# First attention: which engine splits the exponentials and the row maxima, and from which memory

### What is the reference?

```python
def _L1_attn_ref(x, Wq, bq, Wk, bk, Wv, bv, Wo, bo):
    q, k, v = ...                      # (x @ W.T + b), 32 heads, 16 channels each
    scores = jnp.einsum('bhqd,bhkd->bhqk', q, k) / math.sqrt(hd)
    scores = jnp.where(causal, scores, -jnp.inf)
    att = jax.nn.softmax(scores, axis=-1)
    out = jnp.einsum('bhqk,bhkd->bhqd', att, v)
    return out.transpose(0, 2, 1, 3).reshape(b, l, d) @ Wo.T + bo
...
x = x + _L1_attn_ref(_layernorm(x, axis=-1), L1_attn_Wq, L1_attn_bq, ...)
```

### Which lines change?

Blocks 1 and 3 (128 and 256 queries) keep their exponential in PSUM: ACT writes it over the scores, and DVE copies the upper part from there and subtracts it there. Scores of the block two later then wait for that lower part instead of the exponential. The upper parts of blocks 5 and 7 (384 and 512 queries) go from DVE to ACT. The maxima are turned unsplit, one step earlier; ACT takes the upper part and DVE the lower from the turned bank, in two tiles that two DMAs bring to the queries. The maximum of a long row is continued from its first part instead of merged by an operation of its own. The normalisation at the end of a set of heads keeps its sum in PSUM.

```diff
-DVE_LO = (1, 3)
+IN_PSUM = (1, 3)
...
-    if p == 2 and 0 <= n + 1 < H1:
+    if p == 1 and 0 <= n + 1 < H1:
         yield "x", n + 1
...
     def wait_hi(eng, s):
-        eng.wait_ge(sem(f"a1_hi_{('act', 'dve')[p % 2]}"), h * HT + p // 2 + 1)
+        if s % TT in IN_PSUM:
+            eng.wait_ge(sem("a1_hi_dve"), att1_share(s, True))
+        else:
+            eng.wait_ge(sem("a1_hi_act"), att1_share(s, False))
...
# ACT
                 def exponent(s):
-                    if s >= 4:
+                    in_psum = s % TT in IN_PSUM
+                    if s >= 4 and not in_psum and (s - 4) % TT not in IN_PSUM:
                         wait_lo(act, s - 4)
                     act.wait_ge(sem("a1_st"), s + 1)
-                    nc.scalar.activation(m.p[s % 4][:, att1_cols(s)], att1_scores(s), ACT.Exp, ...)
+                    to = att1_scores(s) if in_psum else m.p[s % 4][:, att1_cols(s)]
+                    nc.scalar.activation(to, att1_scores(s), ACT.Exp, ...)
...
-                    nc.scalar.activation(m.xrow[h % 2][:, :], ring_bank(key)[0:2 * TT, 0:P], ACT.Copy).then_inc(ring_freed(key), 1)
+                    nc.scalar.activation(m.x_hi[h % 2][:, :], ring_bank(key)[0:TT, 0:P], ACT.Copy).then_inc(sem("a1_x_hi"), 1)
...
-                        if 0 <= s - 1 < TT * H1 and (s - 1) % 2 == 0:
+                        if 0 <= s - 1 < TT * H1 and (s - 1) % TT not in IN_PSUM:
                             hi(s - 1)
...
# DVE
                     if b == i // HT:
-                        ins = nc.vector.tensor_tensor_reduce(..., m.row_mask[:, D - n:D], 1.0, NONE, ALU.add, ALU.max, to)
+                        first = NONE
+                        if b:
+                            ring_done(dve, ("row", h, i, 0))
+                            first = to
+                        ins = nc.vector.tensor_tensor_reduce(..., m.row_mask[:, D - n:D], 1.0, first, ALU.add, ALU.max, to)
...
+                def x_lower(h):
+                    key = ("x", h)
+                    dve.wait_ge(sem("a1_x_hi"), h + 1)
+                    nc.vector.tensor_tensor(m.x_lo[h % 2][:, :], ring_bank(key)[0:TT, 0:P], m.x_hi[h % 2][:, :].bitcast(F32), ALU.subtract)\
+                        .then_inc(ring_freed(key), 1)
 
                 def hi(s):
...
-                    nc.vector.tensor_tensor(m.p_hi[s % 4][:, w], p, p, ALU.max).then_inc(sem("a1_hi_dve"), 1)
+                    nc.vector.tensor_copy(m.p_hi[s % 4][:, att1_cols(s)], att1_scores(s)).then_inc(sem("a1_hi_dve"), 1)
 
                 def lo(s):
...
-                    nc.vector.tensor_tensor(m.p_lo[s % 4][:, w], m.p[s % 4][:, w], m.p_hi[s % 4][:, w].bitcast(F32), ALU.subtract)\
+                    nc.vector.tensor_tensor(m.p_lo[s % 4][:, w], att1_scores(s), m.p_hi[s % 4][:, w].bitcast(F32), ALU.subtract)\
...
# DVE, order of a step
-                        if j == 0 and 0 <= h < H1:
-                            for b in range(2):
-                                ring_done(dve, ("row", h, KEYS[-1], b))
-                            mx = m.mx[h % 2]
-                            chain.sig(nc.vector.tensor_tensor(mx[:, HT:TT], mx[:, HT:TT], mx[:, TT:TT + HT], ALU.max))
+                        if 0 <= s - 1 < TT * H1 and (s - 1) % TT in IN_PSUM:
+                            hi(s - 1)
                         for key in ring_at(n, j):
...
-                            chain.sig(nc.vector.tensor_tensor(m.xs[h % 2][:, 0:TT], mx[:, 0:TT], mx[:, 0:TT], ALU.max))
...
-                            nc.vector.tensor_tensor(m.xs[h % 2][:, TT:2 * TT], m.mx[h % 2][:, 0:TT], m.xs[h % 2][:, 0:TT].bitcast(F32),
-                                                    ALU.subtract).then_inc(sem("a1_xs"), 1)
-                        if 0 <= s - 1 < TT * H1 and (s - 1) % 2:
-                            hi(s - 1)
-                        if 0 <= s - 2 < TT * H1 and (s - 2) % TT in DVE_LO:
-                            lo(s - 2)
+                        if 0 <= s - 1 < TT * H1 and (s - 1) % TT in IN_PSUM:
+                            lo(s - 1)
+                        if j == 2 and 0 <= n + 1 < H1:
+                            x_lower(n + 1)
...
# TensorE
                 def x_rows(h):
-                    pe.wait_ge(sem("a1_xs"), h + 1)
-                    nc.tensor.transpose(bank[0:2 * TT, 0:P], m.xs[h % 2][:, :].bitcast(F32), ident[:, :]).then_inc(full, 1)
+                    ring_done(pe, ("row", h, KEYS[-1], 1))
+                    nc.tensor.transpose(bank[0:TT, 0:P], m.mx[h % 2][:, :], ident[:, :]).then_inc(full, 1)
...
                 def scores(s):
-                    if s >= 2:
+                    if s >= 2 and (s - 2) % TT in IN_PSUM:
+                        wait_lo(pe, s - 2)
+                    elif s >= 2:
                         pe.wait_ge(sem("a1_exp"), s - 1)
```

More of the change, by code:

```diff
@@ L369, in build @@
             m.bias_qk = a("bias_qk", [P, 3 * KT])
-            m.mx = [a(f"mx{i}", [P, TT + HT]) for i in range(2)]
-            m.xs = [a(f"xs{i}", [P, 2 * TT], F32R) for i in range(2)]
-            m.xrow = [a(f"xrow{i}", [2 * TT, P], F32R) for i in range(2)]
+            m.mx = [a(f"mx{i}", [P, TT]) for i in range(2)]
+            m.x_hi = [a(f"x_hi{i}", [TT, P], F32R) for i in range(2)]
+            m.x_lo = [a(f"x_lo{i}", [TT, P], F32R) for i in range(2)]
             m.rec = [a(f"rec{i}", [P, HT * SET]) for i in range(2)]
@@ L537, in att1_row, with att1_share @@
         return 2 * HD1 * 2 * (h % 2)
+    def att1_share(s, in_psum):
+        h, p = divmod(s, TT)
+        each = len(IN_PSUM) if in_psum else TT - len(IN_PSUM)
+        return h * each + sum((q in IN_PSUM) == in_psum for q in range(p)) + 1
     def wait_hi(eng, s):
-        h, p = divmod(s, TT)
-        eng.wait_ge(sem(f"a1_hi_{('act', 'dve')[p % 2]}"), h * HT + p // 2 + 1)
+        if s % TT in IN_PSUM:
+            eng.wait_ge(sem("a1_hi_dve"), att1_share(s, True))
+        else:
+            eng.wait_ge(sem("a1_hi_act"), att1_share(s, False))
     def wait_lo(eng, s):
[L546 to L549, removed]
+        if s % TT in IN_PSUM:
+            eng.wait_ge(sem("a1_lo_dve"), att1_share(s, True))
         else:
-            eng.wait_ge(sem("a1_lo_pool"), h * (TT - len(DVE_LO)) + p - before + 1)
+            eng.wait_ge(sem("a1_lo_pool"), att1_share(s, False))
     def att1_cols(s):
@@ L645, in att1_call @@
                     ring_done(sp, ("x", h))
-                    sp.dma_start(m.q[h % 4][x_rows:x_rows + 2, :].bitcast(F32), m.xrow[h % 2][:, :].bitcast(F32))\
-                        .then_inc(sem(f"a1_x{h % 2}"), 16)
+                    for row, part in ((x_rows, m.x_hi), (x_rows + 1, m.x_lo)):
+                        sp.dma_start(m.q[h % 4][row:row + 1, :].bitcast(F32), part[h % 2][:, :].bitcast(F32)).then_inc(sem(f"a1_x{h % 2}"), 16)
             n = 1
@@ L840, in att1_call @@
                     for j in range(TT):
-                        if n >= 0 and j not in DVE_LO:
+                        if n >= 0 and j not in IN_PSUM:
                             lo(TT * n + j)
@@ L1135, in exponent @@
                 def exponent(s):
-                    if s >= 4:
+                    in_psum = s % TT in IN_PSUM
+                    if s >= 4 and not in_psum and (s - 4) % TT not in IN_PSUM:
                         wait_lo(act, s - 4)
                     act.wait_ge(sem("a1_st"), s + 1)
-                    nc.scalar.activation(m.p[s % 4][:, att1_cols(s)], att1_scores(s), ACT.Exp, scale=HD1 ** -0.5).then_inc(sem("a1_exp"), 1)
+                    to = att1_scores(s) if in_psum else m.p[s % 4][:, att1_cols(s)]
+                    nc.scalar.activation(to, att1_scores(s), ACT.Exp, scale=HD1 ** -0.5).then_inc(sem("a1_exp"), 1)
                 def hi(s):
@@ L1163, in x_row @@
                     if h >= 2:
-                        act.wait_ge(sem(f"a1_x{h % 2}"), 16 * (h // 2))
+                        act.wait_ge(sem(f"a1_x{h % 2}"), 32 * (h // 2))
                     ring_full(act, key)
-                    nc.scalar.activation(m.xrow[h % 2][:, :], ring_bank(key)[0:2 * TT, 0:P], ACT.Copy).then_inc(ring_freed(key), 1)
+                    nc.scalar.activation(m.x_hi[h % 2][:, :], ring_bank(key)[0:TT, 0:P], ACT.Copy).then_inc(sem("a1_x_hi"), 1)
                 def out(n_set, half):
@@ L1655, in maximum @@
                     ring_full(dve, key)
-                    at = i if b == 0 else TT + i - HT
-                    to = m.mx[h % 2][:, at:at + 1]
+                    to, bank = m.mx[h % 2][:, i:i + 1], ring_bank(key)[:, 0:n]
                     if b == i // HT:
-                        ins = nc.vector.tensor_tensor_reduce(ring_bank(key)[:, 0:n], ring_bank(key)[:, 0:n], m.row_mask[:, D - n:D], 1.0, NONE,
-                                                             ALU.add, ALU.max, to)
+                        first = NONE
+                        if b:
+                            ring_done(dve, ("row", h, i, 0))
+                            first = to
```

(53 more changed lines are left out.)

### What did one profiled run look like?

How to read it: one execution, slowest core, us unless ns; L and a number is a source line. 1 busy time by engine, 2 the same in 40 slices (tenths; PEclk the granted TensorE clock), 3 DMA queues, 4 the chain that set the end, 5 groups by cost and what they waited for, 6 DMA issues and landing times. The chain is left out here.

```text
span 3288.0 us, 41002 instructions
## 1 busy us (share of the span) xinstructions
PE 2804.2 (85%) x13960; PEld 2310.6 (70%) x13960; DVE 1936.5 (59%) x3642; ACT 1314.0 (40%) x2435; POOL 1223.8 (37%) x728
## 2 busy tenths in 40 slices
PE   7999999998788887886666779998989898889877
PEld 5787787786566666674554557777777777777765
DVE  4534434545788889754455356665666565656663
ACT  3333333332455556422332224444444353534441
POOL 3454445443766667540220331322223132323222
PEclk9999999999899999996787789998999999999988
DMA  3222222222211111021111210100000000000001
GB/s 115 87 96 89 94 96 86 86 81 99 42 36 33 28 24 28 13 80 52 48 39 43 74 48 8 38 10 30 10 29 19 19 19 19 20 20 20 20 27 55
DMA packets 36731, 154.39 MB, mean 47 GB/s; under 512 B 7481, under 2 KB 8505, under 8 KB 36609
## 3 DMA queue, kind: packets, MB, share of 16 engines
q1 hardware_dynamic: 36608, 152.75, 14.8%
HBM read 137.56 MB, written 2.10 MB: 42 GB/s over the span
## 5 line engine op out<-in xcount | busy, mean ns | idle before, releaser
L708 POOL TENSOR_TENSOR w_lo<-raw,w_hi 128x1024 fp32r<-128x1024 f32 (+1 forms) x288 | 570.2, 1992 | 650.8 <-ACT w_hi L879 648.6
L829 POOL TENSOR_TENSOR a_p_lo<-a_p,a_p_hi 128x1024 fp32r<-128x1024 f32 (+2 forms) x192 | 324.9, 1712 | 170.9 <-DVE a_p_hi L1672 102.0
L879 ACT ACTIVATE w_hi<-raw 128x1024 fp32r<-128x1024 f32 (+1 forms) x272 | 225.1, 845 | 349.9 <-PE Y L415 126.5
L775 POOL TENSOR_TENSOR a_rot<-a_rot,a_by_sin 128x640 f32<-128x640 f32 x64 | 100.3, 1567 | 695.6 <-DVE a_by_sin L1553 695.6
L413 PE MATMUL W<-xt_hi,w_hi 128*128 128x512 f32 (+1 forms) x696 | 274.1, 394 | 23.6 <-DVE xt_lo L1254 7.8
L415 PE MATMUL W<-xt_lo,w_hi 128*128 128x512 f32 (+1 forms) x696 | 272.7, 392 | 0.0
L414 PE MATMUL W<-xt_hi,w_lo 128*128 128x512 f32 (+1 forms) x696 | 272.4, 391 | 0.0
L1591 DVE TENSOR_TENSOR a_pt_lo<-Y,a_pt_hi 128x512 fp32r<-128x512 f32 (+3 forms) x384 | 210.5, 553 | 74.7 <-ACT a_pt_hi L1065 72.2
L1065 ACT ACTIVATE a_pt_hi<-Y 128x512 fp32r<-128x512 f32 (+3 forms) x384 | 187.4, 493 | 150.5 <-PE Y L2155 148.3
L413 PE MATMUL W<-w_hi,xt_hi 128*128 128x512 f32 x592 | 212.5, 359 | 31.1 <-issue 15.0
L1308 DVE TENSOR_TENSOR g_h_buf<-W,g_s_buf 128x512 f32<-128x512 f32 x76 | 52.5, 691 | 290.9 <-ACT g_s_buf L914 290.9
(11 more groups left out here) (319 smaller groups left out, 7626.1 us busy)
## 6 DMA issues: line engine op xcount, KB each, us to landing
raw<-in_weights SPq DMA_DIRECT2D x168, 768.0 KB, 4.2
a_k<-a_stage_hi SPq DMA_DIRECT2D x64, 64.0 KB, 2.3
a_q<-a_stage_hi SPq DMA_DIRECT2D x64, 64.0 KB
x<-in_x SPq DMA_DIRECT2D x2, 1024.0 KB, 7.6
a_k<-a_stage_lo SPq DMA_DIRECT2D x32, 64.0 KB, 2.4
a_q<-a_stage_lo SPq DMA_DIRECT2D x32, 64.0 KB
out<-x SPq DMA_DIRECT2D x1, 2048.0 KB, 7.1
f_bias<-in_ffn_b SPq DMA_DIRECT2D x6, 256.0 KB
```

What stands on the lines that cost most here:

```text
L708: nc.gpsimd.tensor_tensor(w_lo[to][:, lo:hi], raw[:, slot, lo:hi], w_hi[to][:, lo:hi].bitcast(F32), ALU.subtract).then_inc(sem(f"w_lo_{par ...
L829: nc.gpsimd.tensor_tensor(m.p_lo[s % 4][:, w], m.p[s % 4][:, w], m.p_hi[s % 4][:, w].bitcast(F32), ALU.subtract)\
L879: nc.scalar.activation(w_hi[slot][:, lo:hi], raw[:, slot, lo:hi], ACT.Sign if sign else ACT.Copy)\
```

### What were the times without the change?

| what | value |
|---|---|
| median of 3 runs | 3298.75 us (3285.93 to 3300.64) |
| profiled execution | 3289.85 us, span 3288.0 us |
| first to last score block of this layer | 857.8 to 1368.6 us, 32 heads |
| PE busy over the span | 2804.2 us (85%) |
| DVE busy over the span | 1936.5 us (59%) |
| ACT busy over the span | 1314.0 us (40%) |
| POOL busy over the span | 1223.8 us (37%) |
| busy from 1200 to 1300 us: PE, DVE, ACT, POOL | 80.45, 90.06, 58.35, 67.42 us |

### What was expected?

The prediction took PE to set the pace once DVE was relieved: 65 us of waits gone, 34 us of new waits back, 18 us more won, about 49 us off. It forecast 3250 us, range 3215 to 3278 us.

### Faster or slower?

The edit saved 1.2% of the run time.

| | before | after |
|---|---|---|
| median | 3299.69 us (3285.93 to 3303.37, 4 runs) | 3260.43 us (3249.86 to 3264.12, 4 runs) |
| ratio | | 0.9883, 95% interval 0.9847 to 0.9920 |
| profiled execution, span | 3288.0 us | 3260.0 us |
| the layer, first to last score block | 510.6 us | 477.7 us |
| the rest of the span | 2777.4 us | 2782.3 us |

The kernel is 39 us faster (by the interval, 26 to 50 us). In the two profiled executions the layer is 32.9 us shorter; the rest of the program is 4.9 us longer there, with the same work.

The account below looks back on a forecast made before the run.

Parts of the forecast that it names:

- the busiest engine: In the first attention, DVE is busiest at 89.57 of 100 us, PE has 78.19; neither is full.
- TensorE's waits for DVE's lower part: In the first attention, 30.5 us of PE idle time ended with a DVE lower part; should go almost wholly.
- the split maxima: In the first attention, 21.8 plus 12.6 us of PE idle time ended with the split maxima; should go almost wholly.
- 14.3 to about 8 us per head for DVE: In the first attention, DVE's work falls this far, so it stops being the limit and PE sets the pace.
- the long durations as a mark of DVE's operations with two SBUF inputs: On DVE, such operations are far longer than their sizes ask: 128 columns 2150 ns, 8 columns 1130 ns.
- The term that was mis-sized: Scores of blocks 3 and 5 newly wait for DVE, roughly 0.8 us each, 51 us unhidden, 34 us staying.
- a last term of 18 us: In the first attention, a further gain of 18 us from ACT's shorter waits and fewer stretches at a lower clock.
- several waits in one chain: New waits, ACT's list and POOL's lower parts line up; PE loses over 2 us more per head, about 3325 us.

### Why was the prediction right, and what was mis-sized?

**The main cause.** The kernel became 39 us faster (3299.69 to 3260.43 us) because DVE's operations with two inputs in SBUF stood still while POOL ran its own, TensorE, in the layer's score loop, waited for what came out of them, and the change took them off its path. In the kernel before, a DVE copy of 128 columns took 2150 ns and one of 8 columns 1130 ns. With POOL's operations cut to 128 columns, and DVE's instructions untouched, the same two took 287 and 266 ns. The change gave DVE operations that take an input from PSUM, at 287 and 268 ns; its busy time in the layer fell from 447.3 to 286.8 us and TensorE's idle time from 101.2 to 74.2 us. The Trainium skill, page "SBUF — State Buffer", section "SBUF: two separate sides", has the rule: VectorE with two SBUF inputs and a GpSimd operation that reads SBUF take turns on a shared pair of ports, for a whole instruction. The traces agree on DVE's side; POOL's 1024-column operation took 2392 ns before and 2377 after, so its side shows little.

**What the prediction had right.** It named DVE as the busiest engine (89.57 of 100 us) and forecast that TensorE's waits for DVE's lower part (30.5 us) and for the split maxima (34.4 us) would go; both did. It forecast 14.3 to about 8 us per head for DVE; the layer's totals give 14.0 and 9.0 over 32 heads. The time lies in its range, 3215 to 3278 us, 10 us above its point of 3250.

**What it left open.** It read the long durations as a mark of DVE's operations with two SBUF inputs and did not name POOL. That was enough for this change, which takes such operations away, but it is half the cause: in the same kernel the upper parts of 256, 384 and 512 columns, also with both inputs in SBUF, took 416, 550 and 792 ns, not far from the 421, 554 and 684 ns that they take with POOL's operations cut short. In the timeline the one of 256 columns runs while POOL is idle. Two of them (384 and 512 columns) are what the change gives to ACT.

**The term that was mis-sized.** The prediction saw that scores would newly wait for DVE's lower part, and reckoned 0.8 us each, 51 us if nothing hides it, and 34 us after hiding a third. The trace has 55.6 us over 60 waits, 0.93 us each: nothing was hidden. TensorE runs its list in order, and the scores come right behind its own last row of first scores; DVE must still take that row's maximum and then the lower part. With the lower part moved ahead of the maximum the wait fell to 25.7 us, and the kernel took 3238.98 us.

**The sum, as measured in the layer.** Gone: 64.9 us of TensorE waiting for DVE. New: 55.6 us. Won from shorter waits before the product with the values, for POOL (19.6 to 8.6) and for ACT (8.4 to 2.5): 16.9 us. That makes 26.2 of the 27.1 us that idle time fell by. TensorE's busy time fell by a further 5.8 us, which gives 32.9 us. The prediction had a last term of 18 us, for shorter waits for ACT and fewer stretches at a lower clock. In its place the trace has about 23, so its size is near, but by luck: 5.9 us are waits for ACT, 11.0 are waits for POOL, which had no price, and the mean granted clock is 0.97 in both kernels; what shortened the matmul time by 5.8 us was not traced. What the medians show beyond 32.9 us lies within their interval and was not traced either.

**Parts of the change alone can be slower.** The prediction gave 3 in 100 to a slower kernel, at 3325 us, by several waits in one chain. The change itself is clear of that, but two kernels with only some of its parts were slower than before. With the maxima alone treated the new way (turned unsplit, split from PSUM) the kernel took 3327.39 us against 3301.81. Of the layer's 23.6 us, 8 are that TensorE waited 42.7 us for the bank of the turned maxima, held until a late DVE subtracts from it, in place of 34.4 us for the split ones; 16.0 are longer matmul time, at a mean granted clock of 0.95. With the other parts (blocks 1 and 3 in PSUM, all other upper parts on ACT) and the old split of the maxima it took 3313.15 against 3295.66: DVE was no longer full (328 of 525 us), and yet an 8-column operation that stood behind POOL for 2.20 us left TensorE idle for 2.52 us before the turn. DVE's load, from which the prediction argued, is thus not what decides. That kernel's idle time was 10.8 us less than in the kernel before; it lost by 25.6 us more matmul time. Giving ACT the two upper parts and nothing else won 15.7 us (3279.94 against 3295.66), so putting blocks 1 and 3 in PSUM on top of it lost some 33 us, while on top of that and the new maxima it won some 15, not clear of the measurement. Why it turns on the maxima is in part open; what the traces show is that with them treated the new way the wait for the turn is gone (34.9 us to none), and with it most of the long waits (16 to 6) and 31.5 us of matmul time.

### What carries over to other kernels?

When a tiny vector operation has a mean of a microsecond or more and no idle time before it, look at what GpSimd runs beside it before its own size is blamed; giving it an input in PSUM takes the wait away, and doing so for some and leaving one on the path of the scores can lose more than it wins. A buffer that is read in place of a copy is held until its last reader, so put that reader ahead of unrelated work in its engine's list. Price a new wait in full unless the waiting engine has other work in front of it. Look at how long the single waits of TensorE are, and not only at their sum.

### What did the runs show of the hardware that was not expected?

How TensorE's idle time is cut up can matter more than its sum. With the old maxima and blocks 1 and 3 in PSUM, idle time in the layer was 90.4 us, 10.8 less than in the kernel before, but the same matmuls were busy for 434.97 us instead of 409.35, with a mean granted clock of 0.92 instead of 0.97. Against the change it is 16.2 us more idle time and 31.5 us more matmul time. Waits of 1.5 us or more in one piece came 16 times in that layer, 9 times before and 6 in the change. Over all kernels here, those with 9 such waits or fewer had a mean clock of 0.97 or 0.98, and those with 14, 16 and 31 had 0.96, 0.92 and 0.95; so their number goes with the clock, but does not give it, and what does was not tested.

One such place: TensorE idled 2.52 us, ran one matmul, idled 0.38 us, and then the granted clock averaged 0.58 over the next 4.1 us, which is mostly the level of 1.2 GHz, and 512 columns took 0.63 us instead of 0.39; then it was 1.00 again. The Trainium skill, "TensorE: Matmul & The Clock Gate", section "What's actually happening", says the same of the two levels: the gate goes by how busy the engine has just been.

Copying 128 columns of float32 on DVE takes 287 ns from PSUM and 287 ns as a two-input operation from SBUF when POOL is short, and 256 columns take 419 ns from PSUM in the change and 416 ns from SBUF in the kernel before: PSUM is not the faster memory for it, only the one that POOL doesn't stand in front of.
